# Leaving out the matmuls on zeros inside a recurrence, and keeping those ahead of it

## The chip, the cores and the metric

The kernel runs on one core of a Trainium2 chip. The metric is the device time of one execution in microseconds, the median of three runs. The engines of the core are TensorE (PE, with its weight loads listed as PEld), VectorE (DVE), ScalarE (ACT), GpSimd (POOL) and SyncE (SP), which issues most of the DMAs.

## The reference, cut to what matters

The input `x` is 32 images of 64 channels, 16 x 16 pixels. A normalisation over the channels, a 3 x 3 convolution with hashed weights, and a residual; then every pixel becomes a token, which is normalised and goes through a recurrence over all 256 pixels, for all 32 images at once; the result is added to the token.

```python
x = x + conv(_ln_c(x)) * layer_factor          # 3x3, 64 -> 64 channels
t = _to_tokens(x)                              # 32 images, 256 tokens, 64 channels
t = t + _L0_ffn_ref(_ln_t(t), ...)

def step(carry, xs):                           # 256 times, one after the other
    h, c = carry
    i_t = sigmoid(xi_t + h @ V_i)
    g_t = tanh(xg_t + h @ V_c)
    o_t = sigmoid(xo_t + h @ V_o)
    c_new = h * c + i_t * g_t
    h_new = o_t * tanh(c_new)
    return ((h_new, c_new), h_new)
```

The forget gate of the reference is computed and not used; the kernel leaves it out.

## The kernel before, in words

All is laid out with channels on the partitions. One image row (16 pixels of 32 images, 512 tokens) is a row of the kernel, and a row has 16 steps of the recurrence, one a pixel. Each engine has a program of its own, written out by hand, and the engines wait for one another by semaphores. Row 0 and the loops over rows call `row(r, parity)`; the last row has only steps.

On TensorE a step (line 418) is three matmuls of float32 weights on the last h: two into `z_ic` and one into `z_o`, each of 32 columns. A float32 matmul shows as two in the profile, so a step has four into `z_ic` and two into `z_o`. It waits for `h_ready`. From there ScalarE takes a sigmoid and a tanh (lines 538, 540), then the sigmoid of o (542); VectorE makes the new c by a scan (672); ScalarE takes its tanh (544); VectorE makes the new h (681) and h times c (683). The next step of TensorE waits for h.

Between the steps `row` places the work on later rows, by the number `w` of the step: the centring of x three rows ahead (`center_x`, w 0), the centring of the tokens (`center_t`, w 3), the variances (`var_x`, w 4, `var_t`, w 6 and 7), the spreading of the inverse deviations (w 8 and 10), the two projections of the next row (w 13 and 14) and the nine taps of the convolution two rows ahead, as `TAPS_AT` gives them: one behind steps 4, 6, 7, 9, 11, 12 and 15, two behind step 5. VectorE adds the residual in steps 0 to 2, and its steps 1 and 2 are longer by that.

`fill(n)` (lines 423 to 426) issues n matmuls of a tile of zeros, 256 bfloat16 columns each, into a part of `g_ps` that nothing reads. `FILL` gives how many stand behind each step of a row, 35 in all; `LAST_FILL` gives how many stand behind each step of the last row. Ahead of the recurrence stand 34 (`START_FILL`) and 4 more.

Of the kernel before, what the change touches and what calls it, by code (L numbers as in the profile page):

```python
# [58 lines left out]


TAPS_AT = {4: (0,), 5: (1, 2), 6: (3,), 7: (4,), 9: (5,), 11: (6,), 12: (7,), 15: (8,)}
FILL = {0: 4, 1: 6, 2: 6, 4: 1, 6: 1, 7: 1, 9: 4, 11: 4, 12: 4, 15: 4}
FILL_COLS = 256
START_FILL = 34
LAST_FILL = 6
LAST_STEPS = 2
PARTS = 4

# [1 line left out]
def metaformer_block(nc, x, pool, conv_bias, layer_factor, u, v, b, out):  # L70

    ctx = ExitStack()
    with ctx:
# [234 lines left out]
        def _(pe):  # L308
# [39 lines left out]
            def taps(k, which):  # L348
                if which[0] == 0:

                    pe.wait_ge(xn_done, k + 1)
                    if not (isinstance(k, int) and k == 0):
                        pe.wait_ge(tok_done, PARTS * k)
                for tap in which:
                    dy, dx = divmod(tap, 3)
                    if (dy, dx) == (2, 0):

                        pe.wait_ge(xn_done, k + 2)
                    last = nc.tensor.matmul(  # L359
                        conv_ps[:], w_taps[:, tap, :],  # L360
                        xn[:, bass.ds(k + dy, 1), :, dx : dx + WW].rearrange("p r b w -> p (r b) w"),
                        start=(tap == 0), stop=(tap == TAPS - 1),
                    )
                if which[-1] == TAPS - 1:
                    last.then_inc(conv_ready, 1)
# [46 lines left out]
            def step(r, parity, w):  # L412

                if not (isinstance(r, int) and r == 0 and w == 0):
                    pe.wait_ge(h_ready, WW * r + w)
                slot = (parity * WW + w - 1) % (2 * WW)
                for gate, ready in ((I, zi_ready), (G, zg_ready), (O, zo_ready)):
                    nc.tensor.matmul(  # L418
                        z_of(gate, parity, slice(w * B, (w + 1) * B)), v_sb[:, gate, :],
                        hist[:, slot, :], start=False, stop=True, skip_group_check=True,  # L420
                    ).then_inc(ready, 1)

            def fill(n):

                for _ in range(n):
                    nc.tensor.matmul(g_ps[0:C, 0:FILL_COLS], fill_sb[:, 0:C], fill_sb[:], start=True, stop=True)  # L426

            def row(r, parity):
                for w in range(WW):
# [17 lines left out]
                    if w in TAPS_AT:  # L447
                        taps(r + 2, TAPS_AT[w])
                    fill(FILL.get(w, 0))

# [45 lines left out]
            for w in range(WW):  # L496
                step(HH - 1, 1, w)
                fill(LAST_FILL)

# [258 lines left out]
```

## Time and profile before

| | us |
|---|---|
| median of 3 runs | 436.59 (436.35 to 437.44) |
| profiled execution | 436.27 |
| its span, first to last instruction | 434.2 |
| TensorE busy (share of the span) | 374.3 (86%) |
| VectorE busy | 223.6 (51%) |
| ScalarE busy | 207.8 (48%) |
| GpSimd busy | 64.4 (15%) |

The mean granted clock of TensorE is 0.984 of full speed. A busy TensorE isn't TensorE at its peak, because matmuls are pipelined and their ends are modelled; the starts are recorded. DMA moves 13 GB/s in the mean and is busy in the first 11 us above all.

### The profile page before, as it was taken

How to read it: one execution, taken by the hardware profiler on the slowest of the kernel's cores; microseconds unless marked ns; L12 is line 12 of the kernel's file. 1: busy time of each engine (PE TensorE's matmuls, PEld its weight loads, DVE VectorE, ACT ScalarE, POOL GpSimd, SP SyncE). 2: the span in 40 equal slices, each digit the busy share in tenths (PEclk: the TensorE clock that was granted, in tenths of full speed). 3: DMA queues.
4: the chain of work that ended last, by engine and by line, in shares of the span. 5: the costliest groups of instructions: out<-in, count | busy, mean ns of one | idle time of the engine just before them, and what ended most of it. 6: DMA issues, size and time to landing. Idle time of an engine off the chain costs nothing.

```text
span 434.2 us, 9955 instructions
## 1 busy us (share of the span) xinstructions
PE 374.3 (86%) x3141; PEld 241.6 (56%) x3141; DVE 223.6 (51%) x937; ACT 207.8 (48%) x1132; POOL 64.4 (15%) x72
## 2 busy tenths in 40 slices
PE   8998989899898989989898988989898998889763
PEld 6865646465555646555554645555464655556442
DVE  4135555535555554555555563555555455555442
ACT  2216454454545545464545544464544545464442
POOL 6410011110101111100111111010111110011101
PEclk9899999989999999999999998999999999999998
DMA  6800000100001000010001000010001000010001
GB/s 156 165 0 3 2 0 2 25 2 0 0 0 24 0 2 0 0 24 0 0 0 24 0 0 0 0 24 0 0 0 24 0 0 0 0 24 0 13 2 12
DMA packets 25133, 5.72 MB, mean 13 GB/s; under 512 B 22656, under 2 KB 24848, under 8 KB 25120
## 3 DMA queue, kind: packets, MB, share of 16 engines
q1 hardware_dynamic: 22352, 5.00, 6.1%
q10 hardware_dynamic: 2384, 0.39, 0.5%
q0 software_dynamic: 384, 0.16, 0.3%
q8 instruction: 7, 0.11, 0.1%
q14 instruction: 6, 0.05, 0.0%
HBM read 3.46 MB, written 3.21 MB: 15 GB/s over the span
## 4 chain that ended last, share of the span: by engine, by line
PE 63%; DVE 15%; ACT 13%; issue 6%; DMA 2%; ACTq 0%
PE conv_ps L359 21%; PE z_ic L418 15%; PE g_ps L426 12%; DVE c_ps L672 7%; ACT ih L538 5%; ACT g_ps L540 5%; DVE hist L681 5%; PE ln_ps L382 4%; PE z_o L418 4%; ACT c_ps L544 3%; DVE tok L650 3%; PE ln_ps L318 3%; PE ln_ps L329 2%; PE z_ic L402 2%; DMA x_sb<-in_x 2%
## 5 line engine op out<-in xcount | busy, mean ns | idle before, releaser
L672 DVE TENSOR_TENSOR_SCAN c_ps<-g_ps,ih 64x64 f32<-64x64 f32 x256 | 76.8, 300 | 123.6 <-ACT g_ps L540 117.4
L418 PEld LDWEIGHTS z_ic<-hist,v_sb 128*64 128x64 f32 x1024 | 51.4, 135 | 130.3 <-DVE hist L681 128.7
L418 PE MATMUL z_ic<-hist,v_sb 128*64 128x32 f32 x1024 | 79.5, 232 | 51.5 <-DVE hist L681 50.3
L538 ACT ACTIVATE ih<-z_ic 64x32 f32<-64x32 f32 x256 | 49.6, 194 | 143.3 <-PE z_ic L418 141.4
L426 PE MATMUL g_ps<-fill_sb 128*64 128x256 bf16 x659 | 105.7, 284 | 1.1 <-DVE fill_sb L592 1.1
L359 PE MATMUL conv_ps<-xn,w_taps 128*128 (+1 forms) x306 | 101.0, 428 | 0.0
L426 PEld LDWEIGHTS g_ps<-fill_sb 128*64 128x64 bf16 x659 | 64.1, 112 | 42.5 <-issue 40.4
L681 DVE TENSOR_TENSOR hist<-c_ps,o_sb 64x32 f32<-64x32 f32 x256 | 46.7, 182 | 49.7 <-ACT c_ps L544 49.2
L418 PE MATMUL z_o<-hist,v_sb 128*64 128x32 f32 x512 | 72.2, 223 | 0.0
L544 ACT ACTIVATE c_ps<-c_ps 64x32 f32<-64x32 f32 x256 | 42.8, 167 | 52.7 <-DVE c_ps L672 44.7
L359 PEld LDWEIGHTS conv_ps<-xn,w_taps 128*128 128x128 f32 x306 | 49.9, 195 | 6.3 <-issue 1.2
L683 DVE TENSOR_TENSOR ih<-c_ps,hist 64x32 f32<-64x32 f32 x256 | 46.9, 183 | 8.9
L418 PEld LDWEIGHTS z_o<-hist,v_sb 128*64 128x64 f32 x512 | 50.5, 139 | 0.0
L542 ACT ACTIVATE o_sb<-z_o 64x32 f32<-64x32 f32 x256 | 47.8, 187 | 3.1
L540 ACT ACTIVATE g_ps<-z_ic 64x32 f32<-64x32 f32 x256 | 44.3, 173 | 3.0
L266 POOL TENSOR_TENSOR out_sb<-tok,hist 64x512 f32<-64x512 f32 (+1 forms) x16 | 20.2, 1264 | 167.1 <-DVE hist L681 167.1
L254 POOL TENSOR_TENSOR rstd<-var,mhalf 128x4 f32<-128x4 f32 x18 | 18.2, 1014 | 143.1 <-ACT var L520 143.1
L650 DVE SCALAR_TENSOR_TENSOR tok<-conv_ps,lf_col,xb_sb 64x128 f32<-64x128 f32 x64 | 27.6, 435 | 7.6 <-PE conv_ps L359 4.7
L259 POOL TENSOR_TENSOR rstd<-var,mhalf 128x4 f32<-128x4 f32 x16 | 16.1, 1008 | 51.0 <-ACT var L531 51.0
L382 PE MATMUL ln_ps<-mean_cols,sq 128*128 128x1 f32 x128 | 18.8, 252 | 0.0
L402 PE MATMUL z_ic<-tn,u_sb 128*128 128x512 f32 x32 | 17.9, 641 | 0.0
L372 PE MATMUL ln_ps<-tok,center_mat 128*64 128x512 f32 x32 | 16.8, 606 | 1.2 <-DVE tok L650 1.2
(64 smaller groups left out, 224.8 us busy)
## 6 DMA issues: line engine op xcount, KB each, us to landing
out<-out_sb SPq DMA_DIRECT2D x7, 256.0 KB, 3.8
x_sb<-in_x SPq DMA_DIRECT2D x2, 832.0 KB, 8.8
pool_rows<-in_L_conv_shared_weight SPq DMA_DIRECT2D x1, 1088.0 KB, 5.8
x_sb<-in_x ACTq DMA_DIRECT2D x2, 192.0 KB, 6.7
out<-out_sb SPq DMA_DIRECT2D x2, 128.0 KB, 3.5
w_rows<-pool_rows POOLq DMA_DIRECT2D x3, 20.0 KB, 2.7
w_rows<-pool_rows SPq DMA_DIRECT2D x3, 20.0 KB, 2.6
bias_col<-in_L_conv_bias ACTq DMA_DIRECT2D x2, 0.2 KB, 3.2
```

What stands on the lines that cost most here:

```text
L359: last = nc.tensor.matmul(conv_ps[:], w_taps[:, tap, :], xn[:, bass.ds(k + dy, 1), :, dx : dx + WW].rearrange("p r b w -> p (r b) w"), sta ...
L382: last = nc.tensor.matmul(var2_ps[:, n : n + 1], sq2[:, n * P : (n + 1) * P], mean_cols[:, 0:1], start=True, stop=True)
L418: nc.tensor.matmul(z_of(gate, parity, slice(w * B, (w + 1) * B)), v_sb[:, gate, :], hist[:, slot, :], start=False, stop=True, skip_group_c ...
L426: nc.tensor.matmul(g_ps[0:C, 0:FILL_COLS], fill_sb[:, 0:C], fill_sb[:], start=True, stop=True)
L538: nc.scalar.activation(ih[:, :, 0], z_of(I, parity, cols), ACT.Sigmoid)
L540: nc.scalar.activation(zero_g_pairs[:, :, 1], z_of(G, parity, cols), ACT.Tanh).then_inc(ig_ready, 1)
L542: nc.scalar.activation(o_sb[:], z_of(O, parity, cols), ACT.Sigmoid)
L544: nc.scalar.activation(tanh_c, c_now, ACT.Tanh).then_inc(th_ready, 1)
L650: nc.vector.scalar_tensor_tensor(tok[0:C, parity, :, s * HB : (s + 1) * HB].rearrange("p w b -> p b w")[:, images], conv_ps[half].rearrang ...
L672: nc.vector.tensor_tensor_scan(state, zero_g, ih[:].rearrange("p b e -> p (b e)"), 0.0, ALU.mult, ALU.add).then_inc(c_ready, 1)
L681: nc.vector.tensor_tensor(hist[0:C, slot, :], tanh_c, o_sb[:], ALU.mult).then_inc(h_ready, 1)
L683: nc.vector.tensor_tensor(ih[:, :, 1], c_now, hist[0:C, slot, :], ALU.mult).then_inc(hc_ready, 1)
```

## The change

Inside the recurrence the matmuls on zeros are no longer issued: none behind the steps of a row, none behind the steps of the last row. Those ahead of the recurrence stay, and so does every other instruction, in its order.

```diff
-FILL = {0: 4, 1: 6, 2: 6, 4: 1, 6: 1, 7: 1, 9: 4, 11: 4, 12: 4, 15: 4}
+FILL = {}
 FILL_COLS = 256
 START_FILL = 34
-LAST_FILL = 6
+LAST_FILL = 0
 LAST_STEPS = 2
 PARTS = 4
```

## Rows read from the trace of the kernel before

**Rows 1.** The page: the engines' busy time, and the chain that ended last.

```profile
PE 374.3 (86%) x3141; PEld 241.6 (56%) x3141; DVE 223.6 (51%) x937; ACT 207.8 (48%) x1132; POOL 64.4 (15%) x72
...
PE conv_ps L359 21%; PE z_ic L418 15%; PE g_ps L426 12%; DVE c_ps L672 7%; ACT ih L538 5%; ACT g_ps L540 5%; DVE hist L681 5%; PE ln_ps L382 4%; PE z_o L418 4%; ACT c_ps L544 3%; DVE tok L650 3%; PE ln_ps L318 3%; PE ln_ps L329 2%; PE z_ic L402 2%; DMA x_sb<-in_x 2%
```

**Rows 2.** The page's costliest groups: line, engine, names, count; busy us, mean ns; idle before.

```profile
L426 PE MATMUL g_ps<-fill_sb 128*64 128x256 bf16 x659 | 105.7, 284 | 1.1 <-DVE fill_sb L592 1.1
```

**Rows 3.** Timeline of TensorE, row 7: start us, us, instruction, count, [idle before].

```profile
206.49 0.31 PE L418 MATMUL z_ic<-hist,v_sb 128*64 128x32 f32 x4
...
208.01 0.31 PE L418 MATMUL z_ic<-hist,v_sb 128*64 128x32 f32 x4
...
211.40 0.31 PE L418 MATMUL z_ic<-hist,v_sb 128*64 128x32 f32 x4 [0.84 <-DVE hist L681]
...
212.92 0.31 PE L418 MATMUL z_ic<-hist,v_sb 128*64 128x32 f32 x4 [0.25 <-DVE hist L681]
...
213.27 0.61 PE L329 MATMUL ln_ps<-mean_cols,sq 128*128 128x2 f32 x4
213.74 0.68 PE L359 MATMUL conv_ps<-xn,w_taps 128*128 x2
...
215.96 0.31 PE L418 MATMUL z_ic<-hist,v_sb 128*64 128x32 f32 x4
...
219.01 0.30 PE L418 MATMUL z_ic<-hist,v_sb 128*64 128x32 f32 x4
...
220.52 0.31 PE L418 MATMUL z_ic<-hist,v_sb 128*64 128x32 f32 x4 [0.63 <-DVE hist L681]
...
221.51 0.62 PE L426 MATMUL g_ps<-fill_sb 128*64 128x256 bf16 x4
222.04 0.31 PE L418 MATMUL z_ic<-hist,v_sb 128*64 128x32 f32 x4
...
231.17 0.31 PE L418 MATMUL z_ic<-hist,v_sb 128*64 128x32 f32 x4
```

**Rows 4.** Timeline of all engines around the dip of the clock in row 2.

```profile
88.09 0.31 PE L418 MATMUL z_ic<-hist,v_sb 128*64 128x32 f32 x4 [0.22 <-DVE hist L681]
...
88.43 0.19 ACT L538 ACTIVATE ih<-z_ic 64x32 f32<-64x32 f32 x1 [0.61 <-PE z_ic L418]
...
89.97 0.57 PE L418 MATMUL z_ic<-hist,v_sb 128*64 128x32 f32 x4
...
90.58 0.19 ACT L538 ACTIVATE ih<-z_ic 64x32 f32<-64x32 f32 x1 [0.73 <-PE z_ic L418]
...
90.69 1.97 PE L359 MATMUL conv_ps<-xn,w_taps 128*128 x4
...
92.59 0.31 PE L418 MATMUL z_ic<-hist,v_sb 128*64 128x32 f32 x4
```

**Rows 5.** Timeline of TensorE around the dip of the clock in row 9.

```profile
262.28 0.31 PE L418 MATMUL z_ic<-hist,v_sb 128*64 128x32 f32 x4 [0.26 <-DVE hist L681]
...
266.70 0.31 PE L418 MATMUL z_ic<-hist,v_sb 128*64 128x32 f32 x4
```

**Rows 6.** Stretches: bounds, length, busy us (count) by engine, granted clock, DMA, GB/s.

```profile
85.60:89.00 3.40, 2.47 (x22) 1.29 (x20) 1.86 (x8) 1.83 (x10) 0.00 (x0) 1.00 0.21 36
89.00:92.40 3.40, 3.40 (x14) 2.15 (x13) 1.18 (x6) 2.00 (x9) 0.26 (x1) 0.50 0.00 0
...
208.50:211.90 3.40, 1.93 (x24) 1.28 (x22) 2.71 (x10) 1.89 (x11) 0.00 (x0) 1.00 0.00 0
...
259.70:263.10 3.40, 2.30 (x21) 1.16 (x19) 1.85 (x8) 1.66 (x10) 0.00 (x0) 1.00 0.00 0
263.10:266.50 3.40, 3.40 (x15) 2.20 (x14) 1.26 (x6) 1.89 (x9) 0.06 (x1) 0.50 0.00 0
```

**Rows 7.** The same view, the matmuls on zeros alone: bounds, length, busy (count), clock.

```profile
85.60:89.00 3.40, 0.26 (x3) 1.00 0.21 36
...
208.50:211.90 3.40, 1.29 (x11) 1.00 0.00 0
```

## The prediction

> **What bounds the kernel now.** I read the page's busy shares and its chain of waits first [rows 1]. TensorE is busy for 86% of the span, no other engine but the weight loads of TensorE itself reaches 52%, and the mean granted clock is 0.984. That looks like a kernel bound by TensorE, and the chain of waits on the same page even puts 12% of the span on the matmuls on zeros (g_ps L426). The table of groups says how many these are: 659 [rows 2], of which 38 stand ahead of the recurrence and stay. The other 621 (35 in each of 15 rows, 6 in each of the 16 steps of the last row) are what goes.
>
> The timeline of TensorE in one clean row corrects the first impression [rows 3]. A step of the recurrence begins with its four z_ic matmuls, so the distance between two such starts is the length of a step. Row 7 begins at 206.49 and the next at 231.17: 24.68 us for 16 steps. The step from 219.01 to 220.52 has no matmul on zeros and takes 1.51 us; the step from 220.52 to 222.04 has four of them (0.62 us) and takes 1.52 us. So the length of a step at the full clock is set by the loop of dependences h, TensorE, two ScalarE functions, the scan, tanh, the product for h, and the matmuls on zeros lie in time in which TensorE would wait. That the chain of waits walks through them only says that they end at about the moment at which the next h comes.
>
> The third view is the clock by stretches and the timeline around its dips [rows 4 to 7]. In the recurrence the clock was granted at full speed (2.4 GHz) but for two stretches, 89.0 to 92.4 and 263.1 to 266.5, both at 0.50 (1.2 GHz). In the first, the step that began at 88.09 took until 89.97 and the next until 92.59: 4.50 us for the two [rows 4]; in row 7 the same two steps took 215.96 - 212.92 = 3.04 us [rows 3]. One low stretch cost 1.46 us. The second, steps 4 and 5 of row 9: 266.70 - 262.28 = 4.42 us [rows 5], so 1.38 us. Together 2.84 us, 1.42 each.
>
> What did TensorE do before it fell? In 85.6 to 89.0 and in 259.7 to 263.1 it ran 22 and 21 matmuls, in the first only three of them on zeros [rows 6, 7]. In 208.5 to 211.9, the lightest steps of a row (steps 1 and 2, which carry nothing but the recurrence and zeros), it was busy for less, 1.93 us, but 11 of its 24 matmuls were on zeros, and the clock stayed full. So the share of busy time doesn't tell when the clock falls; what the first fall shows is that it followed a stretch nearly bare of the matmuls on zeros, and the second came at the same place of a row.
>
> **The change part by part.** Its sum is made against the profiled execution, 436.27 us (span 434.2, 2.07 around it), which is 0.3 us under the median of 436.59.
>
> Removed work: 621 matmuls, off the path at the full clock by the two neighbouring steps above. Direct gain: 0, between -0.01 and +0.01 us a step, 256 steps, so within 3 us either way. Nothing else of any queue is moved: no DMA, no wait, no order. The start (34 and 4 matmuls on zeros) is as before.
>
> Clean base: without the two low stretches the execution would be 436.27 - 2.84 = 433.43 us.
>
> Clock: this is the cover that goes. Without the matmuls on zeros, TensorE runs from 208.01 (one step after the row's start) to 211.40 only the twelve 32-column matmuls of steps 1 and 2. This is barer than either stretch that came before a fall, and it comes in each of 15 rows. I therefore expect the clock to fall at least once in every row. The price of a step at 1.2 GHz comes from [rows 4]: the six z matmuls occupy TensorE from 89.97 to 90.69, 0.72 us, and two taps (four matmuls of 256 columns) from 90.69 to 92.59, 1.90 us, so 0.95 us a tap. From the start of z to ScalarE's first function took 90.58 - 89.97 = 0.61 us there, against 88.43 - 88.09 = 0.34 us at full clock; a part of the 0.27 us is a matmul on zeros queued ahead of z, and I take 0.15.
> - Steps 3, 5, 8, 10, 13 and 14 carry as much streaming as two taps (a product of 512 columns, two taps, or eight matmuls of 128 columns): 0.72 + 1.90 = 2.62 us, above 1.52, so TensorE becomes their bound: about 1.0 us more each (the eight short ones I take somewhat lower).
> - Steps 4, 6 and 7 carry four short matmuls and one tap; the four take 213.74 - 213.27 = 0.47 us at full clock [rows 3], doubled 0.94: 0.72 + 0.94 + 0.95 = 2.61 us, again about 1.0 more.
> - Steps 0, 9, 11, 12 and 15 carry one product of 256 columns: 0.72 + 0.95 = 1.67 us, 0.15 more. Steps 1 and 2 carry none: 0.15 more for the later z.
>
> A row wholly at 1.2 GHz would cost 9 x 1.0 + 7 x 0.15 = 10.0 us more. A row with a single low stretch like the two measured costs 1.42 us. Between these ends lies the unknown: how much of a row is at the low clock. The nearest rows are the two falls, which ended after 3.4 us, while TensorE was busy throughout [rows 6]. The fall comes here out of steps 1 and 2, so it lies on steps 3 to 5, all of them dear ones. Then, at half speed, the same work of steps 6 to 8 is drawn out, and behind step 8 the single taps of 9, 11, 12 and 15 have lost their four zeros each. So I take two low stretches a row, the first at 1.42, the second at 1.20 because a part of it lies on cheap steps: 2.62 us a row, 15 rows, 39.3 us. The last row has nothing but z in its steps once the zeros go: low throughout, 16 x 0.15 = 2.4 us. What is late next is TensorE itself: the queue of a dear step delays the next z, and with it ScalarE and VectorE, which then wait longer.
>
> Sum: 433.43 + 39.3 + 2.4 = 475.1 us. **Forecast: 475 us**, 8.8% slower; its own range 460 to 500 (about 1.6 to 4.2 us a row).
>
> The rule that speaks against this: the Trainium skill ("TensorE: Matmul & The Clock Gate", section "Why this matters for your kernels") advises to keep long idle gaps out from between matmul bursts if the clock is to stay. By that rule alone the change would be harmless, as the z matmuls come every step and leave no long gap; the sum would be 433 to 436. The trace doesn't agree: both falls came out of stretches in which TensorE was busy for 2.47 and 2.30 of 3.4 us, so that no gap there was longer than 1.1 us.
>
> **The rivals.**
> - The clock holds, or falls as rarely as before, as the recurrence alone issues matmuls every 1.5 us. For it: the share of busy time alone didn't decide (1.93 us busy held, 2.47 us fell) [rows 6]. Against it: the fall at 89.0 followed a stretch with 3 matmuls on zeros, and the stretch that held had 11 [rows 7]. Time: 433.4 with no fall, 436.3 with two; it decides if fewer than two of the 15 rows see a fall. This is the side of faster or no change. Chance 0.07.
> - One low stretch a row, and the clock comes back each time as it did twice: 433.43 + 15 x 1.42 + 2.4 = 457.1 us. For it: both measured stretches ended after 3.4 us. Against: these came back in steps that still had zeros behind them. 453 to 460. Chance 0.18.
> - The clock, once down, stays down through most of a row: with steps 3 to 8 at the low price, 6 us a row, 433.43 + 90 + 2.4 = 526 us; all of it low, 433.43 + 15 x 10.0 + 2.4 = 586 us. For it: nothing in the trace shows a return without zeros near by, and at 1.2 GHz the same matmuls are spread over more time. Against: TensorE is then busy without a pause in nine steps of sixteen, and it was in that state that both stretches ended. Over 500. Chance 0.15.
> - The forecast, 460 to 500: chance 0.60.
>
> **How the numbers follow.** The time is that of the likeliest case. The range takes in the single stretch a row from its upper part on and the long low stretches up to steps 3 to 8 in every row: 455 to 525, which leaves out 0.07 for the held clock, some 0.05 for the lowest part of the second rival and some 0.06 at the top. A difference of 0.3% (1.3 us) is about what a measurement of this kernel can tell from none. Faster: the held clock without falls, 0.03. Same: the held clock with a few, 0.04. Slower: 0.93.
>
> **What would show it.** In the profile after: the g_ps group has 38 matmuls; the digits of the granted clock in the page drop to 7 to 9 in all slices of the recurrence, a mean of about 0.8; steps 1 and 2 of a row still take about 1.6 and 1.8 us; steps at the full clock still take 1.52 us (if they are shorter, the zeros were on the path after all); steps 3 to 5 take 2.4 to 2.6 us in most rows, with VectorE's scan waiting longer; rows last 27 to 28 us. The forecast is wrong if the clock is full in most rows, if rows with a low clock are no longer than 26 us, or if they last over 29.

## The result and the profile after

The changed kernel takes 524.47 us (median of four runs, 520.94 to 525.68) where the kernel before takes 436.47: a ratio of 1.200, with a 95% interval from 1.194 to 1.206. That is 88 us slower. The forecast was 475 us; its direction held, its size was less than half of what came. The profiled execution of the changed kernel took 524.20 us. A run over 1.5% above the fastest of its kernel counts as slow and enters no ratio; medians and ranges below are of all runs.

The page of the changed kernel, with its lines on busy time, on the slices of TensorE's busy time and granted clock (tenths), and the group of the matmuls on zeros:

```profile
PE 432.3 (83%) x2520; PEld 280.9 (54%) x2520; DVE 224.3 (43%) x937; ACT 207.4 (40%) x1132; POOL 64.3 (12%) x72
...
PE   7979789796978979798897969979797987979632
...
PEclk9895856658585675658567585666757576585755
```

```profile
L426 PE MATMUL g_ps<-fill_sb 128*64 128x256 bf16 x38 | 6.4, 343 | 1.1 <-DVE fill_sb L592 1.1
```

Beside [rows 1], TensorE runs 621 instructions fewer and is busy for 58 us longer, 432.3 against 374.3, while the busy time of VectorE, ScalarE and GpSimd is what it was, within 0.7 us. The group of [rows 2] has shrunk from 659 to 38, as intended. Busy time grows here although work went, because the clock is slower: the digits of the granted clock swing between 5 and 8 through the recurrence, and its mean fell from 0.984 to 0.661.

One row of the recurrence, by the same stretches as [rows 6]; columns are bounds, length, then the busy time and count of TensorE, its weight loads, VectorE, ScalarE and GpSimd, the granted clock, DMA share and GB/s:

```profile
62.40:65.80 3.40, 1.48 (x14) 0.93 (x14) 2.21 (x9) 1.63 (x10) 1.27 (x1) 1.00 0.00 0
65.80:86.30 20.50, 19.11 (x104) 13.23 (x104) 8.09 (x34) 7.69 (x45) 2.02 (x2) 0.50 0.00 1
86.30:96.50 10.20, 6.87 (x53) 3.37 (x52) 6.03 (x26) 4.70 (x28) 1.27 (x1) 1.00 0.09 15
```

Out of steps 0 and 1, in which TensorE ran 14 matmuls, the clock falls at 65.8. It stays at half speed for 20.5 us although TensorE is busy for 93% of them (19.11 of 20.50), and comes back for 10.2 us until the next row's bare steps. In this trace each of the 15 rows has such a fall, in its steps 1 to 3, and then 17.1 to 27.3 us at half speed, 20.5 in eleven of them.

The timeline of TensorE through that row, the z_ic matmuls that begin steps, the centring product behind step 0 (L318) and, at the end, the z_ic matmuls that begin the last row (start us, us, instruction, count, idle before):

```profile
62.72 0.31 PE L418 MATMUL z_ic<-hist,v_sb 128*64 128x32 f32 x4 [0.47 <-DVE hist L681]
...
63.07 0.70 PE L318 MATMUL ln_ps<-x_sb,center_mat 128*128 x2
64.23 0.31 PE L418 MATMUL z_ic<-hist,v_sb 128*64 128x32 f32 x4 [0.46 <-DVE hist L681]
...
65.83 0.43 PE L418 MATMUL z_ic<-hist,v_sb 128*64 128x32 f32 x4 [1.17 <-DVE hist L681]
...
67.74 0.43 PE L418 MATMUL z_ic<-hist,v_sb 128*64 128x32 f32 x4 [1.27 <-DVE hist L681]
...
69.39 0.42 PE L418 MATMUL z_ic<-hist,v_sb 128*64 128x32 f32 x2
...
72.02 0.43 PE L418 MATMUL z_ic<-hist,v_sb 128*64 128x32 f32 x4
...
74.60 0.43 PE L418 MATMUL z_ic<-hist,v_sb 128*64 128x32 f32 x4
...
77.18 0.43 PE L418 MATMUL z_ic<-hist,v_sb 128*64 128x32 f32 x4
...
79.76 0.43 PE L418 MATMUL z_ic<-hist,v_sb 128*64 128x32 f32 x4
...
81.40 0.43 PE L418 MATMUL z_ic<-hist,v_sb 128*64 128x32 f32 x4
...
83.12 0.43 PE L418 MATMUL z_ic<-hist,v_sb 128*64 128x32 f32 x4
...
84.77 0.32 PE L418 MATMUL z_ic<-hist,v_sb 128*64 128x32 f32 x1
...
86.72 0.31 PE L418 MATMUL z_ic<-hist,v_sb 128*64 128x32 f32 x4 [0.21 <-DVE hist L681]
...
88.24 0.31 PE L418 MATMUL z_ic<-hist,v_sb 128*64 128x32 f32 x4 [0.47 <-DVE hist L681]
...
92.80 0.31 PE L418 MATMUL z_ic<-hist,v_sb 128*64 128x32 f32 x4 [0.47 <-DVE hist L681]
...
491.39 0.31 PE L418 MATMUL z_ic<-hist,v_sb 128*64 128x32 f32 x4 [0.47 <-DVE hist L681]
```

The row lasts 92.80 - 62.72 = 30.08 us against 24.68 in [rows 3]. Steps 5, 6 and 7 take 2.58 us each (72.02 to 79.76), with no idle time ahead of z: TensorE sets their length. Steps 3, 8 and 10 take 1.65, 1.64 and 1.65 us, step 9 1.72. From 86.72 on, at the full clock and without any matmul on zeros, a step is 1.52 us again.

### The profile page after: what moved, and what is told of

It reads as the page before. It is cut to its first block, busy times and chain, and to the rows that moved or that the text cites. A ratio compares the mean times of both kernels' runs of the same rounds, so it can differ in the third digit from the quotient of the medians.

```text
span 522.0 us, 8713 instructions
## 1 busy us (share of the span) xinstructions
PE 432.3 (83%) x2520; PEld 280.9 (54%) x2520; DVE 224.3 (43%) x937; ACT 207.4 (40%) x1132; POOL 64.3 (12%) x72
## 4 chain that ended last, share of the span: by engine, by line
PE 64%; DVE 14%; ACT 13%; issue 7%; DMA 1%; ACTq 0%; DVEq 0%
PE conv_ps L359 22%; PE z_ic L418 17%; DVE c_ps L672 7%; PE ln_ps L382 6%; ACT ih L538 5%; PE ln_ps L393 5%; PE z_o L418 5%; ACT g_ps L540 5%; DVE hist L681 4%; PE ln_ps L372 3%; ACT c_ps L544 3%; PE ln_ps L329 3%; DVE tok L650 3%; PE z_ic L402 2%; DMA x_sb<-in_x 1%
## 5 line engine op out<-in xcount | busy, mean ns | idle before, releaser
L418 PEld LDWEIGHTS z_ic<-hist,v_sb 128*64 128x64 f32 x1024 | 75.2, 181 | 214.1 <-DVE hist L681 172.6
L418 PE MATMUL z_ic<-hist,v_sb 128*64 128x32 f32 x1024 | 108.5, 278 | 79.7 <-DVE hist L681 77.1
L359 PE MATMUL conv_ps<-xn,w_taps 128*128 (+1 forms) x306 | 152.8, 614 | 0.0
L418 PE MATMUL z_o<-hist,v_sb 128*64 128x32 f32 x512 | 91.3, 268 | 0.0
L359 PEld LDWEIGHTS conv_ps<-xn,w_taps 128*128 128x128 f32 x306 | 73.9, 286 | 9.1 <-issue 1.2
L418 PEld LDWEIGHTS z_o<-hist,v_sb 128*64 128x64 f32 x512 | 72.6, 195 | 0.0
L372 PE MATMUL ln_ps<-tok,center_mat 128*64 128x512 f32 x32 | 29.8, 1031 | 1.2 <-DVE tok L650 1.2
L650 DVE SCALAR_TENSOR_TENSOR tok<-conv_ps,lf_col,xb_sb 64x128 f32<-64x128 f32 x64 | 27.3, 431 | 7.8 <-PE conv_ps L359 4.9
L393 PE MATMUL ln_ps<-ident,rstd 128*64 128x128 f32 x128 | 30.3, 416 | 0.0
L382 PEld LDWEIGHTS ln_ps<-mean_cols,sq 128*128 128x128 f32 x128 | 28.8, 314 | 2.1
L393 PEld LDWEIGHTS ln_ps<-ident,rstd 128*64 128x64 f32 x128 | 25.0, 223 | 0.3 <-issue 0.3
```

Of the source, the lines that this page charges most:

```text
L359: last = nc.tensor.matmul(conv_ps[:], w_taps[:, tap, :], xn[:, bass.ds(k + dy, 1), :, dx : dx + WW].rearrange("p r b w -> p (r b) w"), sta ...
L372: nc.tensor.matmul(tc, center_mat[:, 0:C], tok[:, parity].rearrange("p w b -> p (w b)"), start=True, stop=True).then_inc(tc_ready, 1)
L382: last = nc.tensor.matmul(var2_ps[:, n : n + 1], sq2[:, n * P : (n + 1) * P], mean_cols[:, 0:1], start=True, stop=True)
L393: last = nc.tensor.matmul(rstd2_ps[:, n * P : (n + 1) * P], rstd2[:, n : n + 1].broadcast_to([P, C]), ident[:], start=True, stop=True,)
L418: nc.tensor.matmul(z_of(gate, parity, slice(w * B, (w + 1) * B)), v_sb[:, gate, :], hist[:, slot, :], start=False, stop=True, skip_group_c ...
```

## The experiments

Two theories were written down ahead of the runs. A: the clock falls in every row because steps 1 and 2 are bare, and what costs is the low stretch that follows. B: every part of a row needs its own zeros. All edits below are against the kernel before.

**Zeros behind steps 0 to 2 only.**

```diff
-FILL = {0: 4, 1: 6, 2: 6, 4: 1, 6: 1, 7: 1, 9: 4, 11: 4, 12: 4, 15: 4}
+FILL = {0: 4, 1: 6, 2: 6}
-LAST_FILL = 6
+LAST_FILL = 0
```

> The matmuls on zeros behind steps 0, 1 and 2 of a row come back (16 of the 35), the other 19 of a row and those of the last row stay out. Theory A (the clock falls in the bare steps 1 and 2, and what it costs is the long low stretch that follows; the rest of a row holds the clock by its own work): rows go back to about 24.7 us, with a low stretch left in a few of them, the last row at about 26.1 us as in the changed kernel; 438 to 452 us. Theory B (every part of a row needs its zeros): the clock falls later in the row instead, rows of 28 us or more, 485 us or more.

Measured: 442.97 us against 435.60, ratio 1.0172 (1.0145 to 1.0198). The 16 matmuls of these three steps bring back 81 of the 88 us. The page's line of the granted clock, and a row by stretches around the first low stretch of its recurrence:

```profile
PEclk9699999989999996999989999999987968999655
```

```profile
61.00:85.70 24.70, 19.85 (x171) 12.05 (x167) 13.53 (x58) 12.14 (x70) 3.29 (x3) 1.00 0.03 5
85.70:89.80 4.10, 3.17 (x27) 1.97 (x26) 2.40 (x9) 2.32 (x13) 0.00 (x0) 1.00 0.27 44
89.80:93.20 3.40, 3.40 (x17) 1.94 (x15) 1.03 (x5) 1.94 (x8) 0.82 (x1) 0.50 0.00 0
```

In this trace nine of the 15 rows hold the full clock without any zeros behind steps 3 to 15. The other six have low stretches of 3.4 to 10.2 us (3.4 in the one shown, as in the kernel before); the last row, whose six zeros a step were out too, is low nearly throughout. Theory A came out, B fell.

The stretch shown also bears on the prediction. It began at 89.8, in step 4 of its row, as the two of the kernel before did, and it too lasted 3.4 us, though here no matmul on zeros stands near it: the row's last ones are behind step 2.

**Zeros everywhere but behind steps 0 to 2.**

```diff
-FILL = {0: 4, 1: 6, 2: 6, 4: 1, 6: 1, 7: 1, 9: 4, 11: 4, 12: 4, 15: 4}
+FILL = {4: 1, 6: 1, 7: 1, 9: 4, 11: 4, 12: 4, 15: 4}
```

> The opposite half: the 19 matmuls on zeros behind steps 4 to 15 stay, and the 6 behind each step of the last row; those of steps 0, 1 and 2 go. Theory A: the clock falls in every row in steps 1 to 3 all the same, and the zeros behind steps 4 to 12 then run at the low clock, where TensorE has no time to spare, so nothing is won back but the last row's 1.8 us: 520 to 545 us, not below the changed kernel by more than 2 us and perhaps above it. Theory B: at least half of the 88 us comes back: 480 us or less. Theory C (the zeros behind steps 9 to 12 bring the clock back sooner): low stretches shorter than 20 us, 490 to 515.

Measured: 525.01 us, ratio 1.2063 (1.2032 to 1.2094): no faster than with none at all. Bounds, length, busy by engine, clock, as above:

```profile
128.00:131.40 3.40, 1.19 (x14) 0.69 (x14) 2.48 (x10) 1.91 (x11) 0.00 (x0) 1.00 0.00 0
131.40:148.50 17.10, 16.85 (x91) 11.87 (x90) 5.63 (x25) 5.86 (x34) 2.02 (x2) 0.50 0.00 0
148.50:158.80 10.30, 8.75 (x69) 4.71 (x67) 5.72 (x26) 4.48 (x28) 1.27 (x1) 1.00 0.00 0
```

The clock falls out of the bare steps as before, in step 3 and with 17.1 us at half speed in twelve of the 15 rows, 20.5 in three. But what the shorter stretch gives is used up by the zeros that run at half clock in steps where TensorE is the bound: 98.5% of the low stretch is busy. So A again, with a part of C (a somewhat earlier return) that wins no time.

**The two edits apart: zeros in the last row only, and in all rows but the last.**

```diff
-FILL = {0: 4, 1: 6, 2: 6, 4: 1, 6: 1, 7: 1, 9: 4, 11: 4, 12: 4, 15: 4}
+FILL = {}
```

> Only the 6 matmuls on zeros behind each step of the last row come back. Its row took 26.12 us in the changed kernel and 24.33 before, so all theories of the clock expect 1.8 us less than the changed kernel, 521 to 523 us, if the clock comes back in the last row as soon as the zeros run; if it stays low there, no gain, and at 1.2 GHz six zeros and z fit into a step, so no loss either.

```diff
-LAST_FILL = 6
+LAST_FILL = 0
```

> The other part of the change alone: the rows keep all 35 matmuls on zeros, only the last row loses its six a step. Its steps go from 1.52 to 1.64 us at 1.2 GHz, 15 of them: 1.8 us more than the kernel before, 437.2 to 437.6 us beside 435.6. If the last row's clock doesn't fall or costs nothing: no change.

Measured: 520.83 us (515.63 to 526.37) with `FILL` empty, 3.6 us under the changed kernel, though with a spread too wide to hold a difference of 1.8; and 437.81 against 436.18 with `LAST_FILL` at 0, ratio 1.0033 (1.0002 to 1.0065), 1.6 us more where 1.8 was expected. The steps are clearer than the totals. Steps of the last row in the changed kernel, and then in the kernel with zeros there:

```profile
501.10 0.43 PE L418 MATMUL z_ic<-hist,v_sb 128*64 128x32 f32 x4 [1.00 <-DVE hist L681]
...
502.75 0.43 PE L418 MATMUL z_ic<-hist,v_sb 128*64 128x32 f32 x4 [1.00 <-DVE hist L681]
```

```profile
500.68 0.31 PE L418 MATMUL z_ic<-hist,v_sb 128*64 128x32 f32 x4 [0.56 <-DVE hist L681]
...
502.20 0.31 PE L418 MATMUL z_ic<-hist,v_sb 128*64 128x32 f32 x4 [0.56 <-DVE hist L681]
```

A step is 1.65 us without zeros and 1.52 with them. This is the bare price of the half clock where TensorE has nothing but z: about 0.12 us a step, 1.8 us for the last row. The edit of `FILL`, in the 15 other rows, carries the rest of the 88 us.

**Half the zeros of steps 0 to 2.**

```diff
-FILL = {0: 4, 1: 6, 2: 6, 4: 1, 6: 1, 7: 1, 9: 4, 11: 4, 12: 4, 15: 4}
+FILL = {0: 2, 1: 3, 2: 3, 4: 1, 6: 1, 7: 1, 9: 4, 11: 4, 12: 4, 15: 4}
```

> The kernel before with 2, 3 and 3 matmuls on zeros behind steps 0, 1 and 2 instead of 4, 6 and 6; all others stay. If the clock is lost in proportion to what is left out (theory P), about half the 88 us: 475 to 490. If there is an amount below which a row is lost and above which it is kept (theory S), either 434 to 442 or, with every row lost as in the second half-experiment, 505 to 530.

Measured: 497.86 us (489.54 to 498.13) against 436.18. Three of the four runs fit neither theory by their total, and the fastest, 489.54, is just inside P's 475 to 490; the rows decide. The first product of each row (L318), rows 1 to 5, in the timeline of TensorE (the trace is of the run of 498.13):

```profile
63.73 0.70 PE L318 MATMUL ln_ps<-x_sb,center_mat 128*128 x2
...
88.40 0.70 PE L318 MATMUL ln_ps<-x_sb,center_mat 128*128 x2
...
119.23 0.70 PE L318 MATMUL ln_ps<-x_sb,center_mat 128*128 x2
...
149.74 0.70 PE L318 MATMUL ln_ps<-x_sb,center_mat 128*128 x2
...
174.42 0.70 PE L318 MATMUL ln_ps<-x_sb,center_mat 128*128 x2
```

Row 1 takes 24.67 us and row 4 24.68, as in the kernel before; rows 2 and 3, with the very same instructions, take 30.83 and 30.51. Of the 15 rows, ten are lost like these two (30.4 us and more), three hold and two lie between, at 27.0 us. The loss is by rows, as S has it, and not a like share of each, so a total can come out between. But S's amount isn't the whole of it either: rows with the same zeros fare differently, and what decides for one row isn't shown.

**Zeros behind steps 1 and 2 only, and in the last row.**

```diff
-FILL = {0: 4, 1: 6, 2: 6, 4: 1, 6: 1, 7: 1, 9: 4, 11: 4, 12: 4, 15: 4}
+FILL = {1: 6, 2: 6}
```

> Only the six matmuls on zeros behind steps 1 and 2 and those of the last row: 12 of the 35 of a row. Theory A: most rows hold at 24.67 us, a few more fall than with step 0's four, 440 to 455 us. If the four behind step 0 belong to what holds the clock: most rows fall, over 480.

Measured: 445.11 us (440.26 to 450.97) against 436.18. The page's line of the granted clock (the trace is of a run of 440.97):

```profile
PEclk9899999998999996996999999998698999999999
```

Twelve matmuls a row, in the two steps that have nothing else, save nearly as much as the 16: ten of the 15 rows hold, and five have low stretches of 3.4 to 10.2 us. The four behind step 0 aren't what holds the clock.

**More zeros after the fall: what ends a low stretch?**

```diff
-FILL = {0: 4, 1: 6, 2: 6, 4: 1, 6: 1, 7: 1, 9: 4, 11: 4, 12: 4, 15: 4}
+FILL = {4: 6, 5: 6, 6: 6, 7: 6}
-LAST_FILL = 6
+LAST_FILL = 0
```

> The changed kernel with six matmuls on zeros behind each of steps 4 to 7 and none elsewhere: a test of the return, not of the time. Theory D (once down, the clock comes back when TensorE streams densely, and in steps 4, 6 and 7 half its busy time is weight loads for matmuls of one or two columns): low stretches of 10 to 14 us instead of 20.5, and steps 9 to 12 back at 1.52 us. Theory T (a low stretch lasts its 20 us whatever runs in it): low stretches of about 20 us and steps 4 to 7 at 3.2 to 3.9 us. Time: D 505 to 525; T 545 or more.

Measured: 525.77 us, ratio 1.2054 (1.1965 to 1.2143). Stretches of this kernel, columns as above:

```profile
66.70:77.00 10.30, 9.61 (x49) 6.53 (x50) 2.78 (x12) 3.49 (x18) 1.01 (x1) 0.50 0.00 0
77.00:94.10 17.10, 13.44 (x114) 8.29 (x114) 8.32 (x37) 7.13 (x45) 2.28 (x2) 1.00 0.00 1
94.10:107.70 13.60, 11.14 (x58) 7.80 (x58) 5.14 (x21) 5.28 (x25) 1.01 (x1) 0.50 0.13 21
```

The low stretches are 10.3 and 13.6 us long in place of 20.5 (in all 15 rows one or the other), so their length isn't fixed: matmuls put behind the fall end them earlier. That speaks for D, though the time lies 0.8 us over D's range. The time didn't move, since at half clock these zeros are on the path, and where they run at the full clock, steps 7 and 8 are longer for them too. D's explanation, that weight loads for narrow matmuls keep the clock down, isn't shown by this: the run shows that more matmuls bring the return forward, not which of the others counted for little.

**Two more zeros behind step 3.**

```diff
-FILL = {0: 4, 1: 6, 2: 6, 4: 1, 6: 1, 7: 1, 9: 4, 11: 4, 12: 4, 15: 4}
+FILL = {0: 4, 1: 6, 2: 6, 3: 2, 4: 1, 6: 1, 7: 1, 9: 4, 11: 4, 12: 4, 15: 4}
```

> The kernel before with two more matmuls on zeros behind step 3, where TensorE waits 0.25 us for the next h. If the two falls of the profile of before came of the thin steps 3 and 4, they go, and with them about 2.8 us where a run has two: 433.4 to 434 us in every run, against 435.7 to 437.4 before. If they have another cause, no change; if the two lie on the path, 15 x 0.1 to 0.2 us more, 438 to 440.

Measured: 434.80 us (433.17 to 435.70, twelve runs) against 435.60 (seventeen), ratio 0.9981 (0.9963 to 1.0000). Page and timeline:

```profile
PEclk9999999999999999999999999999999999999998
```

```profile
209.54 0.31 PE L418 MATMUL z_ic<-hist,v_sb 128*64 128x32 f32 x4 [0.84 <-DVE hist L681]
...
210.68 0.38 PE L426 MATMUL g_ps<-fill_sb 128*64 128x256 bf16 x2
211.06 0.31 PE L418 MATMUL z_ic<-hist,v_sb 128*64 128x32 f32 x4
```

No low stretch is left in the recurrence of this profile, and the step with the two zeros takes 1.52 us (209.54 to 211.06). It is the fastest kernel here, by 0.2%, at the edge of what the runs can tell. The expectation of 433.4 to 434 us in every run was missed: five of the twelve runs took 433.2 to 433.7, with mean granted clocks of 0.994 to 0.997, and seven took 434.8 to 435.7, with 0.990 or 0.991. So the clock is still lost somewhere in seven of the runs. The kernel before varies in the same way, 434.2 us at 0.994 to 436.9 at 0.986, which fits runs of it that lose less than the 2.8 us of the two falls of [rows 6] and would explain why the medians differ by less. Where the untraced runs of either kernel lost the clock isn't shown.

## Why the prediction was wrong

- **That the zeros cost nothing at the full clock**: right. Steps 12 to 15 of the changed kernel (86.72 to 92.80) run at 1.52 us without them once the clock is back.
- **Where the clock falls, and that it falls in each of 15 rows**: right. The falls come in steps 1 to 3 of all 15 rows; with zeros behind steps 0 to 2 only, none is left in those steps in the trace; with zeros behind the other steps only, all 15 rows have one there; and the kernel with zeros behind steps 1 and 2 alone narrows it down.
- **The price of a step at 1.2 GHz**: right for steps 4 to 7 (2.63 us measured for 4 and 2.58 for 5 to 7 in the row shown, 2.61 and 2.62 forecast). Too high for step 3 (a product of 512 columns) and steps 8 and 10 (eight matmuls of 128 columns each): 1.64 or 1.65 us measured, 2.62 or somewhat lower forecast. About right for z alone, 0.12 against 0.15.
- **How long the clock stays down**: this is the step that failed. I took two low stretches a row at 1.42 and 1.20 us, from the two short ones of the kernel before (3.4 us each, [rows 6]). The trace shows one stretch a row, 20.5 us in the typical row, and that row costs 30.08 - 24.68 = 5.40 us, not 2.62. Rows 1 to 14 together take 491.39 - 62.72 = 428.67 us, 30.62 each and 5.94 more than in [rows 3]. At that price 15 rows cost 89 us in place of 39.3, which makes up the 49 us between 475 and 524. Rows over 29 us were the prediction's own sign of being wrong.
- **The range**: 455 to 525 holds 524.47 only because its upper edge was set by the next rival; the forecast's own mechanism ended at 500.
- **The rival that named it**: "the clock, once down, stays down through most of a row", with steps 3 to 8 at the low price, gave 6 us a row and 526 us, at a chance of 0.15. Its mechanism came; that its number came so near is partly luck: steps 3 to 8 cost 81.40 - 67.74 = 13.66 us against 220.52 - 211.40 = 9.12 in [rows 3], 4.54 more and not 6, and the rest of the row's 5.40 came from steps 2 and 9 to 11, which it left out. My case against it was that TensorE would be busy without pause and that both earlier stretches had ended in that state. [Rows 6] carries no such conclusion: there the clock fell at step 4. Here it falls two steps earlier, and even the steps from 72.02 to 79.76, which leave TensorE no idle time ahead of z, don't bring it back. Nor do the zeros close by explain the two short stretches, as I held: with zeros behind steps 0 to 2 only, a fall at step 4 was as short.

The Trainium skill ("TensorE: Matmul & The Clock Gate", section "Why this matters for your kernels") warns of long idle gaps, by which rule the clock would have held; the idle times ahead of z in the steps out of which it fell are 0.46 and 1.17 us, so the measurement decides against that use of the rule. Its section "HAM oscillation — how this bites in real kernels" describes a loop that loses the clock in every pass and pays the transition each time. There the trace agrees, with one fall a row, though the section's loop waits for a DMA and this one for the next h.

What stays open is what ends a low stretch. The runs show that it isn't a fixed length (3.4 to 27.3 us), and that steps in which TensorE never waited for h didn't end it by themselves (72.02 to 79.76). The length goes with the place of the fall. In the 15 rows of all these traces a fall at step 4 or later was over after 3.4 to 10.2 us, with or without zeros behind it; one at step 3 after 6.8 or 17.1; one in steps 0 to 2 lasted 20.5 to 27.3, or 10.2 to 13.7 with the zeros behind steps 4 to 7. Why the place matters isn't shown; no run moved the fall alone.

## What to carry to other kernels

Matmuls that compute nothing can be worth a fifth of the time where TensorE waits in a recurrence; look for the barest stretch of the loop, as 12 to 16 of the 35 a row did nearly all the work here, and put them there, not where the engine is already full. When you price the loss of a clock, don't take the length of a low stretch from falls at another place of the loop: take it as unknown and carry the whole loop as the upper case. When an engine's busy time rises after work is taken out, look at its granted clock first.

## What the runs showed of the hardware

- In the changed kernel half the clock cost little where matmuls were few and small: 0.12 us in a step of 1.52 (last row), and 1.64 us in place of 1.52 for step 8 with its eight matmuls of 128 columns. Steps 5 to 7, with taps and narrow matmuls, went from 1.52 to 2.58.
- With half the zeros of steps 0 to 2, rows with the same instructions held the clock throughout (24.67 us, three rows), lost it for 17.1 us or more (30.4 to 32.8 us, ten rows) or for 6.8 us (27.0 us, two rows), along one execution.
- How long the clock stayed low went with where in a row it fell: 3.4 us from step 4 in the kernel before, 17.1 to 27.3 us from steps 1 to 3 in the changed one.
